# Second-order triples in three pieces of 64 products, and seven fields picked on TensorE

**Trace summary.** One profiled execution on the slowest core, in us unless ns is written; L12 is line 12 of the kernel. 1 busy time (PEld: TensorE's weight loads), 2 busy tenths in 40 slices (PEclk: granted clock), 3 DMA queues, 4 the chain that ended last, 5 costly groups with the idle time before them and its releaser, 6 DMA issues.

```text
span 484.1 us, 25535 instructions
## 1 busy us (share of the span) xinstructions
PE 443.3 (92%) x11169; PEld 405.6 (84%) x11169; DVE 339.5 (70%) x1460; ACT 292.3 (60%) x791; POOL 300.2 (62%) x295
## 2 busy tenths in 40 slices
PE   3895627899999999999999999999999999999997
PEld 2565527698999989899999899999999999999996
DVE  6979899889587776678676959687776769665000
ACT  2574447434574757485657656675847585869542
POOL 5887887777777777777777777777777720000000
PEclk9997777789999999999999999999999999999999
DMA  8800001411112111111211111112111100000000
GB/s 275 305 13 14 12 12 16 129 39 43 17 20 41 21 42 18 43 18 23 39 24 40 21 41 20 41 21 41 22 41 22 42 11 10 6 8 8 7 8 2
DMA packets 20910, 19.07 MB, mean 39 GB/s; under 512 B 7952, under 2 KB 19632, under 8 KB 20672
## 3 DMA queue, kind: packets, MB, share of 16 engines
q1 hardware_dynamic: 10848, 11.24, 7.5%
q0 software_dynamic: 9216, 4.74, 6.8%
q10 hardware_dynamic: 736, 1.47, 0.9%
HBM read 16.00 MB, written 0.04 MB: 33 GB/s over the span
## 4 chain that ended last, share of the span: by engine, by line
PE 80%; DVE 7%; POOL 4%; issue 3%; ACT 2%; SPq 2%; DMA 2%; DVEq 0%
PE ps_t L846 29%; PE ps_z L873 22%; PE ps_s L859 11%; PE ps L908 6%; POOL gathered L385 4%; PE ps L898 3%; PE ps L899 3%; SPq L344 2%; PE ps L915 2%; PE ps_z L883 1%; DVE prod L563 1%; DVE late L482 1%; DVE prod L569 1%; ACT tt L672 1%; PE ps L896 1%
## 5 line engine op out<-in xcount | busy, mean ns | idle before, releaser
L385 POOL DMA_INDIRECT gathered<-in_tbl,idx_all x288 | 299.5, 1040 | 90.2 <-issue 87.5
L672 ACT ACTIVATE tt<-ps_t 32x96 f32<-32x96 f32 (+5 forms) x528 | 200.6, 380 | 128.4 <-PE ps_t L846 116.4
L846 PE MATMUL ps_t<-bd,prod 64*64 64x54 f32 (+1 forms) x8192 | 161.4, 225 | 20.5 <-issue 13.6
L846 PEld LDWEIGHTS ps_t<-bd,prod 64*64 64x64 f32 (+1 forms) x8192 | 143.2, 134 | 38.2 <-issue 24.3
L873 PE MATMUL ps_z<-tt,cw 128*128 128x128 f32 x928 | 123.5, 284 | 0.7 <-ACT late L736 0.7
L873 PEld LDWEIGHTS ps_z<-tt,cw 128*128 128x128 f32 x928 | 110.8, 194 | 4.5 <-issue 1.1
L563 DVE TENSOR_TENSOR prod<-et,ps_e 128x16 f32<-128x16 f32 (+3 forms) x832 | 94.5, 191 | 0.0
L569 DVE TENSOR_TENSOR prod<-et,ps_e 128x256 f32<-128x256 f32 (+2 forms) x192 | 81.8, 480 | 1.1
L557 DVE COPY prod<-et 128x208 f32<-128x208 f32 x32 | 8.9, 279 | 89.0 <-PE ps_t L846 84.9
L399 DVE TENSOR_SCALAR one_hot<-ids_b,row_no 125x1024 bf16<-125x1024 f16 x160 | 64.8, 477 | 0.1
L859 PE MATMUL ps_s<-hot_table,one_hot 125*128 125x96 bf16 x1216 | 60.2, 211 | 4.3 <-DVE one_hot L399 3.4
(11 more groups left out here) (110 smaller groups left out, 233.0 us busy)
## 6 DMA issues: line engine op xcount, KB each, us to landing
gathered<-in_tbl,idx_all POOLq DMA_INDIRECT x288
ids_b<-hot_ids SPq DMA_DIRECT2D x14, 256.0 KB
late<-tt SPq DMA_DIRECT2D x144, 6.5 KB
w2t<-in_w2t SPq DMA_DIRECT2D x2, 832.0 KB, 13.4
tt<-in_hot SPq DMA_DIRECT2D x1, 1280.0 KB, 13.7
late<-in_wt ACTq DMA_DIRECT2D x2, 512.0 KB
gathered<-in_wa SPq DMA_DIRECT2D x1, 840.0 KB, 7.8
tt<-in_wb SPq DMA_DIRECT2D x1, 840.0 KB, 9.5
```

The lines of the kernel that those rows point to most:

```text
L385: pool.indirect_dma_start(out=gathered[:, b, f * DIM:(f + 1) * DIM], out_offset=None, in_=tables[f], in_offset=bass.IndirectOffsetOnAxis(a ...
L672: return nc.scalar.activation(dst, src, ACT.Copy)
L846: last = nc.tensor.matmul(ps_t[n][first:end, u * SIDE:(u + 1) * SIDE, j * COLS:(j + 1) * COLS], prod[h][rows, r - h * HR, BASE[n] + first: ...
```

**Timings so far.**

| what | value |
|---|---|
| time, median of three runs | 484.86 us |
| the profiled execution | 486.2 us, span 484.1 us |
| TensorE busy (PE) | 443.3 us, 92% |
| triples, L846 PE, x8192 | 161.4 us busy |
| z2, L873 PE, x928 | 123.5 us busy |
| picks, L859 PE, x1216 | 60.2 us busy |
| VectorE busy | 339.5 us, 70% |
| ScalarE busy | 292.3 us, 60% |
| copies of triples, L672 ACT, x528 | 200.6 us, mean 380 ns |
| GpSimd gathers, L385, x288 | 299.5 us, mean 1040 ns |

**Computes.**

```python
e = stack([tbl_f[ids[:, f]] for f in range(26)], axis=1)            # 2048 x 26 x 32
x1 = einsum('bik,bjk,hij->bhk', e, e, W1) + b1[None, :, None]       # h = 128
x2 = einsum('bik,bjk,hij->bhk', x1, e, W2) + b2[None, :, None]
z = sum(concatenate([x1, x2], axis=1), axis=-1)                     # 2048 x 256
h = concatenate([z, dense_ctx], axis=1)
h = maximum(h @ W_top1 + b_top1, 0.0)
h = maximum(h @ W_top2 + b_top2, 0.0)
y = h @ W_top3
```

**Modification.** The products of pairs are laid out as three pieces of 64 in place of four (two of them held 64 and two 45 or 64), so a sample takes six matmuls in place of eight; the moving side is 64 columns wide in place of 54, because five products (`lone_products`) stand among the fields as columns of their own. The two banks of triples are filled together and share one semaphore each way: a group is one call, not two. ScalarE copies nine regions a group in place of eight. The rows that z1 and z2 need are moved with 33 DMAs a tile (13 of nine rows, 13 of four, five of one row, and two of several slots) in place of 14 (12 of 13 rows, one of 11, one of 2); z2 pieces from the 17th on read moved rows and wait for them. Field 16 leaves the hot list: 19 gathers and 66 one-hot matmuls a tile in place of 18 and 76, with the indices spread in seven rows of 128.

```diff
-HOT = [16, 17, 20, 23, 24, 25, 2, 10]
+HOT = [17, 20, 23, 24, 25, 2, 10]
...
-IDS_ROW = HOTS * P // 2
-HOT_CHUNKS_OF = [10, 10, 10, 10, 10, 10, 8, 8]
-ROUNDS = [range(0, 4), range(4, 8)]
+IDS_ROW = P
+HOT_CHUNKS_OF = [10, 10, 10, 10, 10, 8, 8]
+ROUNDS = [range(0, 4), range(4, 7)]
...
+PIECE = 64
+LONE = HALF - 1
+LONE_ROWS, LONE_W, LONE_COLS = (0, 3), 8, (3, 8)
+NLONE = LONE_COLS[1] - LONE_COLS[0]
+E_HIGH = 4
+E_LOW = HALF - E_HIGH
+E_AT = PIECE - E_HIGH
+ONE_X = E_LOW
+W_AT = [PIECE, PIECE + BLOCK]
+ONE_W = W_AT[0] + WITHIN
...
+PIECE_AT = [0, 2 * PIECE, PIECE]
+PAIRS = 3 * PIECE
...
+C_LONE = FIELDS + 1
+COLS = C_LONE + NLONE
...
+SUM_ORDER = [*range(0, HALF), *range(2 * HALF, N_PIECES), *range(HALF, 2 * HALF)]
+MOVED_FROM = HALF + OWN_SLOTS
...
+ARRAYS = [(0, 0), (0, 1), (1, 0), (2, 0), (2, 1), (1, 1)]
+
+
+GX_ROWS = HALF * E_LOW + NLONE
+MOVES = 2 * HALF + NLONE + 2
...
             def move_gx(t):
                 p, k = t % 2, t // 2
-                for n in range(2):
-                    sp.wait_ge(t_copied[n], GROUPS * (t + 1))
+                sp.wait_ge(t_copied, GROUPS * (t + 1))
                 wait(sp, z_done, t - 1)
-                places = [gx[p], tt[p][:, SLOT_ONE[1], :], tt[p][:, SLOT_ONE[0], :]]
-                for i, place in enumerate(places):
-                    row, end = GX_FIRST[i], GX_FIRST[i] + GX[i]
-                    while row < end:
-                        d, a = row // HALF, row % HALF
-                        count, at = min(HALF - a, end - row), GX_AT[i] + row - GX_FIRST[i]
-                        sp.dma_start(place[at:at + count, :],
-                                     tt[p][E_AT + a:E_AT + a + count, S_E + d, :]).then_inc(gx_ready[p], 16)
-                        row += count
+                moved = [(gx[p][b * E_LOW:(b + 1) * E_LOW, :], tt[p][0:E_LOW, S_E + b, :]) for b in range(HALF)]
+                moved += [(tt[p][PIECE + b * E_HIGH:PIECE + (b + 1) * E_HIGH, SLOT_ONE[1], :],
+                           tt[p][E_AT:PIECE, S_0 + 1 + b, :]) for b in range(HALF)]
+                moved += [(gx[p][HALF * E_LOW + j:HALF * E_LOW + j + 1, :],
+                           tt[p][ONE_X:ONE_X + 1, S_E + HALF + j, :]) for j in range(NLONE)]
+                (low, low_rows, _), (high, high_rows, _) = lone_rows()
+                moved += [(tt[p][low_rows[0]:low_rows[1], S_1 + low[0]:S_1 + low[1], :],
+                           tt[p][0:E_LOW, S_E + HALF:S_E + HALF + NLONE, :]),
+                          (tt[p][high_rows[0]:high_rows[1], S_1 + high[0]:S_1 + high[1], :],
+                           tt[p][E_AT:PIECE, S_E:S_E + NLONE, :])]
+                for to, of in moved:
+                    sp.dma_start(to, of).then_inc(gx_ready[p], 16)
...
+            def lone_products(t):
+
+                e = et[t % 2]
+                dve.wait_ge(et_done, 3 * t + 2)
+                nc.vector.tensor_tensor(
+                    e[:, :, C_LONE:COLS], e[:, :, C_B + LONE_COLS[0]:C_B + LONE_COLS[1]],
+                    e[:, :, C_B + LONE:C_B + HALF].broadcast_to([P, DIM, NLONE]), ALU.mult).then_inc(et_done, 1)
...
-            def triples_out(t, g, n):
+            def triples_out(t, g):
                 p = t % 2
-                if g == 0 and n == 0:
+                if g == 0:
 
                     wait(act, z_done, t - 1)
-                act.wait_ge(t_done[n], GROUPS * t + g + 1)
+                act.wait_ge(t_done, GROUPS * t + g + 1)
                 samples = slice(g * GR, (g + 1) * GR)
-                c, own = n * C_B, 2 * (1 - n) * BLOCK
-                parts = [(X_AT, BLOCK, own, S_OWN, c + U0 - OWN_FIRST, OWN_SLOTS),
-                         (X_AT, BLOCK, own + BLOCK, S_OWN, c + U0 - OWN_FIRST + OWN_SLOTS, OWN_SLOTS)]
-                if n == 0:
-                    parts += [(0, E_AT, 0, S_0, C_ONE, HALF + 1), (E_AT, HALF, E_AT, S_E, C_B, HALF)]
-                else:
-                    parts += [(0, P, 0, S_1, 0, HALF + 1), (0, BLOCK, E_AT, S_0 + 1, C_B, HALF)]
-                for row, rows, at, s0, c0, count in parts:
+                own = U0 - OWN_FIRST
+                kept = KEPT_AT[1] // BLOCK * BLOCK
+
+                parts = [(0, 0, P, 0, S_0, C_ONE, HALF + 1), (0, PIECE, PIECE, PIECE, S_1, 0, HALF),
+                         (1, 0, PIECE, 0, S_1, 0, HALF + 1),
+                         (0, 0, BLOCK, 2 * BLOCK, S_OWN, own, OWN_SLOTS),
+                         (0, 0, BLOCK, 3 * BLOCK, S_OWN, own + OWN_SLOTS, OWN_SLOTS),
+                         (1, kept, BLOCK, 0, S_OWN, C_B + own, OWN_SLOTS),
+                         (1, kept, BLOCK, BLOCK, S_OWN, C_B + own + OWN_SLOTS, OWN_SLOTS),
+                         (1, 0, BLOCK, 0, S_E, C_B, HALF + NLONE), (0, BLOCK, BLOCK, BLOCK, S_E, C_LONE, NLONE)]
+                for n, row, rows, at, s0, c0, count in parts:
                     last = copy(
                         tt[p][at:at + rows, s0:s0 + count, :].rearrange("p s (q r) -> p s q r", q=QUADS)[:, :, :, samples],
-                        ps_t[n][row:row + rows, :, 0:GR * COLS].rearrange("p q (r s) -> p s q r", s=COLS)[
+                        ps_t[n][row:row + rows, :, :].rearrange("p q (r s) -> p s q r", s=COLS)[
                             :, c0:c0 + count, :, :])
-                last.then_inc(t_copied[n], 1)
+                last.then_inc(t_copied, 1)
...
-                triples_out(s, 0, 0)
-                triples_out(s, 0, 1)
+                triples_out(s, 0)
                 h1_out(s - 2)
-                triples_out(s, 1, 0)
-                triples_out(s, 1, 1)
-                triples_out(s, 2, 0)
+                triples_out(s, 1)
                 h2_out(s - 2)
-                triples_out(s, 2, 1)
+                triples_out(s, 2)
+                if s < LAST:
+                    for i in range(SIDE):
+                        diagonal(s + 1, i)
+                triples_out(s, 3)
                 y_out(s - 2)
-                if s < LAST:
-                    diagonal(s + 1, 0)
-                triples_out(s, 3, 0)
-                if s < LAST:
-                    diagonal(s + 1, 1)
-                triples_out(s, 3, 1)
...
-            def triples(t, g, n):
+            def triples(t, g):
                 p, h = t % 2, g // GPH
-                if g % GPH == 0 and n == 0:
+                if g % GPH == 0:
                     if h == 0:
                         pe.wait_ge(bd_ready, t + 1)
                     pe.wait_ge(prod_ready[h], t + 1)
-                wait(pe, t_copied[n], GROUPS * t + g)
+                wait(pe, t_copied, GROUPS * t + g)
                 for j in range(GR):
                     r = g * GR + j
-                    for first, end in ((0, ARRAY), (ARRAY, ROWS[n])):
-                        for u in range(QUADS // SIDE):
-                            rows = slice(u * ARRAY, (u + 1) * ARRAY)
-                            last = nc.tensor.matmul(
-                                ps_t[n][first:end, u * SIDE:(u + 1) * SIDE, j * COLS:(j + 1) * COLS],
-                                prod[h][rows, r - h * HR, BASE[n] + first:BASE[n] + end],
-                                bd[p][rows, r, :, :], start=True, stop=True)
-                last.then_inc(t_done[n], 1)
+                    for piece, u in ARRAYS:
+                        rows, first = slice(u * ARRAY, (u + 1) * ARRAY), piece % 2 * PIECE
+                        last = nc.tensor.matmul(
+                            ps_t[piece // 2][first:first + PIECE, u * SIDE:(u + 1) * SIDE, j * COLS:(j + 1) * COLS],
+                            prod[h][rows, r - h * HR, PIECE_AT[piece]:PIECE_AT[piece] + PIECE],
+                            bd[p][rows, r, :, :], start=True, stop=True)
+                last.then_inc(t_done, 1)
...
             def z2_part(t, lo, hi):
                 p = t % 2
                 if lo == 0:
-                    for n in range(2):
-                        pe.wait_ge(t_copied[n], GROUPS * (t + 1))
+                    pe.wait_ge(t_copied, GROUPS * (t + 1))
 
                     wait(pe, z_ready, t)
                 for i in range(lo, hi):
-                    nc.tensor.matmul(z2_ps, cw[:, i, :], tt[p][:, pieces[i][1], :],
+                    if i == MOVED_FROM:
+                        pe.wait_ge(gx_ready[p], MOVED * (t // 2 + 1))
+                    c = SUM_ORDER[i]
+                    nc.tensor.matmul(z2_ps, cw[:, c, :], tt[p][:, pieces[c][1], :],
                                      start=(i == 0), stop=(i == N_PIECES - 1))
...
             for s in range(2, TILES):
-                triples(s, 0, 0)
-                if s + 1 < TILES:
+                triples(s, 0)
+                if s == 2:
+                    pick_rows(3, 0)
+                elif s + 1 < TILES:
                     pick_rows(s + 1, 1)
-                triples(s, 0, 1)
                 top1(s - 2)
-                z2_part(s - 1, 0, 4)
-                triples(s, 1, 0)
-                z2_part(s - 1, 4, 10)
-                triples(s, 1, 1)
-                z2_part(s - 1, 10, 15)
```

(180 more changed lines are left out.)

49 lines of the change are left out of this document (22 added, 27 removed).

**Effect.** New time over old: 1.184, so slower.

The changed kernel takes 575.14 us (median of ten runs, 569.14 to 584.42) against 484.23 us beside it: a ratio of 1.184, 95% interval 1.179 to 1.189. The ratio compares fast runs alone, and five of these ten are slow ones, over 1.5% above the kernel's fastest. The change made the kernel slower by about 91 us, three times the 29 us that were forecast. The profiled execution took 576.23 us with a span of 574.3 us.

A forecast was written before the change was run, and what follows sets the result against it. The prediction took TensorE to bound the kernel before, and a two-step loop through SyncE's moves to bind after the change: 484.9 + 8 (loop) + 4 (first tile) + 17 (tail) = 514 us, range 494 to 532 us.

The forecast's parts named there:

- the 29 us that were forecast: Whole kernel: added time of 8 us in the loop, 4 us at the first tile and 17 us in the tail.
- The direction: Whole kernel: the change makes it slower by over 0.5%, chance 0.85.
- The queue's terms: SyncE's queue: 33 issues a tile take 22 to 26 us, say 24, hardly depending on rows, and 2 us to land.
- a loop over two steps: Main loop: triples 18, copies 4, moves 26, z2 pieces and z1 4.5 us, 52.5 us in all, 26.3 us a step.
- 17 us more in the tail: Tail: 24 us of issues for 11 and z2 pieces waiting behind them add 13 + 3.4 us.
- its own 23.1 us: TensorE in the loop: with fewer triples and picks, a step by itself would take 23.1 us.
- 8 us were forecast: Main loop: TensorE waits for moves in each step, about 8 us more over 14 steps.
- not 4 us: Start: the first tile's moves add some 4 us.
- the forecast had 7.2 us: TensorE's triples of a tile: six matmuls for eight, with wider columns, may leave 7.2 us of about 9.3 us.
- The rival that the prediction named: SyncE's issues of one to nine rows take 0.4 us, 14 us a tile; about 456 us; faster by over 0.5%: 0.12.

**Why the prediction was wrong.**

The direction was right, and so was the place: moves of rows, 33 DMAs a tile in place of 14. The size was wrong by a factor of three: 514 us forecast, at most 532 us, and 575.1 us measured. The main cause of the loss is the number of those DMAs, shown both ways: the kernel before with nothing changed but the same rows moved in 33 DMAs took 544.8 us (484.0 us without that), and the changed kernel with 14 of the moves took 511.4 us, 64 us less than the whole change.

The queue's terms held. The forecast took 24 us of issues a tile, hardly less for small moves than for large ones; the trace shows 22.5 to 24.3 us, from the first to the end of the last, with a move of nine rows every 0.74 us (9.67 us for 13) and one of four rows every 0.63 us (8.18 us for 13). It forecast a loop over two steps (moves, pieces that wait for them, triples, copies, the next moves) of 26.3 us a step; after the last gather the steps took 26.1 us, and with two gathers in place of 19 for each tile from the sixth on 27.0 us. It forecast 17 us more in the tail; it was 18.7 us.

The step that failed is that a TensorE with less to do would take its own 23.1 us and lose time only by waiting for moved rows. It held where both the moves and the gathers were few: the changed kernel with 14 moves and two gathers for each tile from the sixth on took 23.8 us a step. It did not hold in the kernel itself. While GpSimd's gathers run, SyncE issuing more than twice as many DMAs slows TensorE itself: steps of 31.3 us up to the last gather against 26.1 us after it, some groups of 96 triples that take 3 to 7 us in place of 2.08 us, waits inside a group that the profile calls "issue". In the kernel before, 33 moves raised the steps from 25.8 to 29.2 us though the queue was busy for only 23.2 us of them and nothing in those steps waited for it; with the gathers thinned out in the same way they went back to 25.8 us. The loop became 54.5 us longer where 8 us were forecast, and about 49 us of that lie in the nine steps with gathers (281.4 us in place of nine of 25.8 us). Part of it is the clock, which fell after some of these stalls: over the nine steps it was 0.96 in the changed kernel and 1.00 before, which by an estimate from that mean costs some 11 us.

Two smaller things were missed too. Tile 2 starts 17.1 us later, not 4 us: the queue's first moves begin at 95.7 us in place of 87.4 us, 12 us more of issues follow, and the z2 pieces that now wait for them keep TensorE idle for 14.5 us up to 120.86 us. And filling both banks as one group leaves TensorE less to do while ScalarE copies: a group's nine copies take 3.58 us, and in the changed kernel with 14 moves TensorE still waited 34.7 us for them in all, where it had waited 1.5 us in the kernel before. That is the likely way in which stalls cost the new layout more than the old one (26.9 us a step with 14 moves and all gathers, 23.8 us with few gathers), since a late group now delays its copies and they the next group; this is read from the traces and was not tried by itself.

Six matmuls in place of eight saved little: a clean tile of triples is four groups of 2.08 us, 8.3 us, where the forecast had 7.2 us.

The rival that the prediction named, issues of 0.4 us that would leave the loop to TensorE, is refuted by the trace, in which no move took less than 0.55 us to issue, and those of four rows mostly 0.58 us. Two sums of the prediction are off by little: by its own terms the step is 23.2 us and not 23.1, and this rival 455 us and not 456. Indices in seven rows are not the cause: with two rows the changed kernel took 571.9 us.

What makes TensorE stop is not shown, but the traces narrow it down. It is not bytes or packets, which were the same in the kernel before with 14 and with 33 moves (20,910 and 20,913 packets, 19.1 MB). It is not the clock alone, which was 0.99 over the slowed steps of the kernel before with 33 moves. It stops where SyncE issues. Take as a pause that two matmul instructions of triples or picks in a row, with no wait of the program between them, start over 0.25 us apart. From 165 to 380 us, while the gathers run, the changed kernel has 39 pauses, the kernel before 10, and 44 with 33 moves. Each of them lies for three quarters or more of its length within issues of SyncE, which fill only 72, 48 and 75% of that time; with the indices in two rows 53 of 54 do. From 405 to 500 us, after the last gather, the changed kernel has none, though SyncE issues for 87% of the time. In its longest stall, up to 205.64 us, TensorE's pieces start 0.6 to 0.7 us apart, which is the pitch of SyncE's moves of four rows beside them (0.63 us). First TensorE, then SyncE:

```profile
198.65 0.35 PE L904 MATMUL ps_t<-bd,prod 64*64 64x64 f32 x4 [0.33 <-issue]
199.33 0.35 PE L904 MATMUL ps_t<-bd,prod 64*64 64x64 f32 x4 [0.33 <-issue]
199.96 0.35 PE L904 MATMUL ps_t<-bd,prod 64*64 64x64 f32 x4 [0.28 <-issue]
200.57 0.36 PE L904 MATMUL ps_t<-bd,prod 64*64 64x64 f32 x5 [0.26 <-issue]
```

```profile
197.32 8.18 SPq L377 DMA_DIRECT2D tt<-tt  x13
```

What TensorE, SyncE's issues and the gathers share is open. One rival is a TensorE that waits for its own instructions, which come as DMA packets. Around another stall, which began at 354 us and held ScalarE until 360.93 us, none came from 350.9 to 359 us and one came from 359 to 361.2 us. But that is the usual count: the changed kernel has 70 packets for 17,922 instructions of TensorE, 256 each, and TensorE started some 260 between that packet and the one before. In the longest stall a packet had landed at 201.7 us, 4 us before the end. Of the 39 pauses only 13 meet such a packet on its way. So the traces speak against this rival.

The Trainium skill, page "Runtime: NRT & Kernel Launch", section "Instruction fetch mechanics", says that an engine's instructions are refilled in 16 KiB blocks through a DMA queue of its own, and that the cost of crossing a block is mostly hidden. The block agrees with the trace, 1.15 MB in 70 packets, 16.4 KB each. That the cost is hidden fits the counts above; no run took the refill away, so it is not shown.

**What to carry to other kernels.**

Count the DMAs that a change issues, not their bytes: an issue of one to 13 rows took about 0.6 to 0.74 us of its queue, so 33 moves in place of 14 doubled the queue's time and lengthened the start, the loop over the moved rows and the tail. A bound engine's time is not a constant either: with the same rows moved in 33 DMAs in place of 14 beside the gathers, the same TensorE work took 29.2 us a step in place of 25.8 us, though it did not wait for them in those steps, so a saving of work on the engine that binds should be weighed against what the change adds to the traffic beside it. Where two buffers are merged into one group, look for what the engine does while the group is copied out.

**What was not expected of the hardware.**

Smaller moves cost almost as much to issue as larger ones, down to one row: 0.59 us against 0.74 us for 13 rows. That much was forecast, but not that issuing them beside the gathers would stop another engine: in the changed kernel all 39 pauses of over 0.25 us within TensorE's triples and picks, from 165 to 380 us, fall into SyncE's issues for most of their length, in the longest stall at SyncE's own pitch of 0.63 us, and from 405 to 500 us, with no gathers left, there are none.

A stall can cost a second time, by the clock. After a stall of the changed kernel that held ScalarE until 360.93 us TensorE idled for 3.27 us, and the granted clock then fell (stretch, length, busy time of the engines, PEclk, DMA):

```profile
361.00:365.00 4.00, 0.73 (x22) 0.57 (x23) 2.77 (x17) 3.88 (x11) 3.09 (x4) 1.00 0.09 15
365.00:369.00 4.00, 3.63 (x90) 3.22 (x84) 0.00 (x0) 0.29 (x2) 3.09 (x4) 0.61 0.17 25
369.00:373.00 4.00, 4.00 (x29) 3.94 (x30) 0.00 (x0) 3.88 (x10) 3.09 (x4) 0.54 0.41 77
```

0.54 is close to the lower level, 1.2 of 2.4 GHz; 16 instructions of z2 took 3.78 us there against 1.95 us at the full clock. The kernel before with 33 moves shows it as well: 16 matmuls that take 1.98 us took 3.48 us at a granted clock of 0.53, right after triples that came in pieces of two and three.
